# Sixteen-head context attention, re-pipelined over batches, with heads accumulated in channel order

### What does this kernel compute?

```python
# layer 1 (L2 has projections and a key mask, L3 projections and an additive mask)
scores = jnp.einsum('bqhd,bkhd->bhqk', q, k)             # 16 heads of 8 channels, 256 x 256
scores = jnp.where(mask == 0, jnp.float32(-1e+20), scores)
attn = jax.nn.softmax(scores / jnp.float32(E ** 0.5), axis=3)
out = jnp.einsum('bhqk,bkhd->bqhd', attn, v).reshape(b, l, e)
out = out @ W_out.T + b_out
# layer 3, feed-forward part: causal attention
scores = jnp.where(causal, scores, jnp.float32(-1e+30))
p = jax.nn.softmax(scores, axis=-1)
```

### Which lines change?

`attend` is written anew. The buffers of stacked queries and keys go from two to four, each loaded whole up to three batches ahead. The maximum goes by a DMA into three more rows of the stacked queries, against rows of ones in the keys, in place of selection matmuls. Four heads write their values to four column groups of one bank, for four rounds that accumulate, with the other columns zero; a second set of value matmuls with columns of ones writes the row sums. So no copy and no placing follow, and the rows of the output weights are permuted to match. The split of the maxima is on GpSimd. The mask of pass A stays a matmul in `l1_xattn`; in `l3_xattn` and `l3_ffn` VectorE adds it while it takes the maximum. In `l3_ffn` half-empty blocks are cut to 128 columns. `layer_norm` clears the value buffer on GpSimd, and the loops over batches are unrolled.

```diff
@@ layer_norm, GpSimd
+                if clear is not None:
+                    nc.gpsimd.memset(clear, 0.0)
@@ attend
-            QS, KS = sb("QS", [P, 2, NG, S], BF16), sb("KS", [P, 2, NG, S], BF16)
+            QS, KS = sb("QS", [P, NP, NG, S], BF16), sb("KS", [P, NP, NG, S], BF16)
...
+                def place_max(n):
+                    sp.wait_ge(nm_kept, n + 1)
+                    for x in range(2):
+                        rows = slice(64 * x + KR, 64 * x + KB)
+                        sp.dma_start(QS[rows, n % NP, :, :], NMT[3 * NG * x:3 * NG * (x + 1), n % 2, :]).then_inc(m_placed, 16)
...
+                def pass_a(n, i):
...
+                    for t in range(2):
+                        keys = P if A.causal and t == 0 else S
+                        mm = nc.tensor.matmul(bankA[x][:, t * S:t * S + keys], QS[r, n % NP, g, t * P:(t + 1) * P], KS[r, n % NP, g, 0:keys], start=(t == 0), stop=(A.hide is None), skip_group_check=True)
+                    if A.hide is not None:
+                        mm = nc.tensor.matmul(bankA[x][:, :], C.identb[:, :], A.hide(n), start=False, stop=True, skip_group_check=True)
...
+                def pass_b(n, sl):
...
+                    for kt in range(2):
+                        q0 = P if A.causal and kt == 1 else 0
+                        for x in range(2):
+                            r = slice(64 * x, 64 * x + KB)
+                            mm = nc.tensor.matmul(bank[:, x, kt * S:(kt + 1) * S - q0], KS[r, p, sl, kt * P:(kt + 1) * P], QS[r, p, sl, q0:S], start=(kt == 0), stop=plain, skip_group_check=True)
...
-                            mm = nc.tensor.matmul(bank[:, x, t * S:(t + 1) * S], sel[r, 2 * sl + x, :], NMT[r, p, :], start=False, stop=True, skip_group_check=True)
...
+                def values(n, q):
...
+                    for sums in range(2):
+                        for kt in range(2):
+                            q0 = P if A.causal and kt == 1 else 0
+                            for j in range(4):
+                                left = C.VZ[:, 2 * n + kt, P * q + 32 * j:P * q + 32 * j + 32] if sums == 0 else ones[:, 24 - HD * q:56 - HD * q]
+                                out = bankO[32 * j:32 * j + 32, sums * S + q0:(sums + 1) * S]
+                                mm = nc.tensor.matmul(out, left, PT[:, (2 * q + j // 2) % 4, j % 2, kt * S:(kt + 1) * S - q0], start=(sums == 0 and kt == 0 and q == 0), stop=(q == 3 and kt == 1), skip_group_check=True)
+                    mm.then_inc(pv_done, 1)
...
-                            mm = nc.tensor.matmul(bankT[:, k * S:(k + 1) * S], place[:, 2 * half + g, k, :], OH[:, half, g, :], start=(half == k == g == 0), stop=(half == g == 1), skip_group_check=True)
...
+                for n in BATCHES:
+                    values(n - 1, 2)
+                    pass_a(n + 1, 5)
+                    pass_a(n + 1, 6)
+                    values(n - 1, 3)
+                    pass_a(n + 1, 7)
+                    pass_b(n, 0)
...
+                    pass_b(n, 7)
+                    pass_a(n + 2, 3)
+                    turn_max(n + 1)
+                    pass_a(n + 2, 4)
...
+                    if A.seen is None:
+                        last = nc.vector.tensor_reduce(mx[:, n % 2, :, x, g], bankA[x].rearrange("p (t k) -> p t k", t=2), AX.X, ALU.max)
+                    else:
+                        for t in range(2):
+                            keys = P if A.causal and t == 0 else S
+                            last = nc.vector.tensor_tensor_reduce(seen[:, x, t, 0:keys], bankA[x][:, t * S:t * S + keys], A.seen(n)[:, t, 0:keys], 1.0, -3e38, ALU.add, ALU.max, accum_out=mx[:, n % 2, t, x, g:g + 1])
...
-                    nc.scalar.activation(PT[:, sl % 2, :, :, :].rearrange("p x t s -> p x (t s)"), bankB[sl % 2], ACT.Exp, scale=A.scale).then_inc(p_ready, 1)
+                    nc.scalar.activation(PT[:, sl % 4, :, 0:SPAN], bankB[sl % 2][:, :, 0:SPAN], ACT.Exp, scale=A.scale).then_inc(p_ready, 1)
-                def keep_out(n, half):
...
@@ l1_xattn (the other stages likewise)
-        layer_norm(nc, C, C.HT)
+        layer_norm(nc, C, C.HT, clear=C.VZ[:, :, :])
...
+            A.hide = lambda b: A.MQ[:, b, :, :].rearrange("p t s -> p (t s)")
@@ l3_xattn
+            A.causal, A.hide = False, None
+            A.seen = lambda b: A.MF[:, :, :]
```

More of the change, by code:

```diff
@@ L785, in split_parts, with value_columns @@
     run_stage(nc, ["hi", "rest1", "mid", "rest2", "lo", "stored"], body)
+def value_columns(C, n, q=None):
+    spread = C.VZ[:, n, :].rearrange("p (q r) -> p q r" if isinstance(n, int) else "p n (q r) -> p n q r", q=4)
+    if q is not None:
+        return spread[:, :, q, 0:P].rearrange("p n (j d) -> p n j d", j=4)[:, :, :, 0:HD]
+    return spread[:, :, 0:P].rearrange("p q (j d) -> p q j d", j=4)[:, :, :, 0:HD]
 def attend(nc, C, A):
     KR = ROWS + (1 if A.key_mask is not None else 0)
+    KB = KR + 3
@@ L797, in attend @@
     LOADS = 4 * sum(n for _, n, _, _ in STACK) + (2 if A.key_mask is not None else 0)
[L798 to L803, removed]
+    NP = 4
+    SETS = 2 if A.key_mask is not None else 1
+    SPAN = P + S if A.causal else 2 * S
@@ L818, in body @@
+            seen = sb("seen", [P, 2, 2, S])
+            neg, nr = sb("neg", [P, 2, 2, NG]), sb("nr", [P, 2, 2, NG])
+            nm = sb("nm", [P, 2, 2, 3, NG], BF16)
+            NMT = sb("NMT", [6 * NG, 2, S], BF16)
+            PT = sb("PT", [P, 4, 2, 2 * S])
+            ones = sb("sum_cols", [P, 56])
+            rec, oT = sb("rec", [P, S]), sb("oT", [P, S])
             block = s.enter_context(nc.Block())
@@ L822, in body @@
             bankO, bankT = C.ps[6], C.ps[7]
-            NMP = bankA[0][:, 0:S // 2].bitcast(BF16)
+            NMP = bankT[:, S:S + S // 2].bitcast(BF16)
+            known = lambda n: 0 <= n < B
+            BATCHES = range(-3, B + 3)
             @block.sync
             def _(sp):
[L827 to L842, removed]
-                    if A.key_mask is not None:
[L844 to L854, removed]
@@ new lines, in load @@
+                def load(n):
+                    p = n % NP
+                    parts = lambda w: C.qk_parts[w, :, :, n * S:(n + 1) * S].rearrange("k (g x d) t -> x k d g t", x=2, d=HD)
+                    sp.wait_ge(ones_set, SETS * (p + 1))
+                    sp.wait_ge(half_set, SETS * (p + 1))
+                    if n >= NP:
+                        sp.wait_ge(b_ready, 8 * (n - NP) + 8)
+                    for s0, count, qp, kp in STACK:
+                        for x in range(2):
+                            for k in range(count):
+                                rows = slice(64 * x + HD * (s0 + k), 64 * x + HD * (s0 + k + 1))
+                                sp.dma_start(QS[rows, p, :, :], parts(0)[x][qp]).then_inc(stacked[p], 16)
+                                sp.dma_start(KS[rows, p, :, :], parts(1)[x][kp + k]).then_inc(stacked[p], 16)
+                    if A.key_mask is not None:
+                        for x in range(2):
+                            sp.dma_start(KS[64 * x + ROWS:64 * x + ROWS + 1, p, :, :], A.key_mask(n)).then_inc(stacked[p], 16)
@@ new lines, in place_max @@
+                def place_max(n):
+                    sp.wait_ge(nm_kept, n + 1)
+                    for x in range(2):
+                        rows = slice(64 * x + KR, 64 * x + KB)
+                        sp.dma_start(QS[rows, n % NP, :, :], NMT[3 * NG * x:3 * NG * (x + 1), n % 2, :]).then_inc(m_placed, 16)
+                load(0)
+                load(1)
+                place_max(0)
+                load(2)
+                for n in range(B):
+                    if n + 3 < B:
+                        load(n + 3)
+                    if n + 1 < B:
+                        place_max(n + 1)
@@ new lines, in _, with turn_max, project @@
+            @block.tensor
+            def _(pe):
+                def pass_a(n, i):
+                    if not known(n):
+                        return
+                    g, x = i // 2, i % 2
+                    if i == 0:
+                        pe.wait_ge(stacked[n % NP], 16 * LOADS * (n // NP + 1))
+                    if 16 * n + i >= 2:
+                        pe.wait_ge(a_max, 16 * n + i - 1)
+                    r = slice(64 * x, 64 * x + KR)
+                    for t in range(2):
[3 more added lines that the diff above has]
+                        mm = nc.tensor.matmul(bankA[x][:, :], C.identb[:, :], A.hide(n), start=False, stop=True, skip_group_check=True)
+                    mm.then_inc(a_ready, 1)
+                def turn_max(n):
+                    if not known(n):
+                        return
+                    pe.wait_ge(nm_ready, n + 1)
+                    if n >= 1:
+                        pe.wait_ge(nm_kept, n)
+                    if n >= 2:
+                        pe.wait_ge(added, n - 1)
+                    for t in range(2):
```

(218 more changed lines are left out.)

320 lines of the change are left out of this document (77 added, 243 removed).

### Where does the old version spend its time?

The page is one execution under the profiler, slowest core; times in us unless marked ns, Lnnn a source line. Parts: engine busy times, 40 slices in busy tenths (PEclk is TensorE's granted clock), DMA queues, the critical chain, the costliest instruction groups (busy, mean ns, idle before and its releaser), DMA issues. The chain is left out here.

```text
span 4724.8 us, 71694 instructions
## 1 busy us (share of the span) xinstructions
PE 3782.6 (80%) x22866; PEld 2297.9 (49%) x22866; DVE 2910.2 (62%) x7820; ACT 2276.9 (48%) x5144; POOL 1339.6 (28%) x913
## 2 busy tenths in 40 slices
PE   4952992377899699789969988996998499939978
PEld 3730330133577377557737755773775134313445
DVE  4456448654787588678758867875886433364433
ACT  1011331133687488568738866884886222223321
POOL 0000000000564366256526634652663000000000
PEclk6555996688899899999989999998999799969989
DMA  0001100110000000000000000000000100011000
GB/s 19 0 5 63 30 15 5 43 35 24 21 5 5 26 5 5 21 8 5 5 25 5 4 22 8 5 5 25 4 5 3 46 22 20 7 50 30 17 27 9
DMA packets 134485, 80.46 MB, mean 17 GB/s; under 512 B 57834, under 2 KB 125304, under 8 KB 134140
## 3 DMA queue, kind: packets, MB, share of 16 engines
q1 hardware_dynamic: 134140, 76.22, 5.6%
HBM read 56.12 MB, written 13.64 MB: 15 GB/s over the span
## 5 line engine op out<-in xcount | busy, mean ns | idle before, releaser
L1642 PE MATMUL psum<-Wqkv,xs 128*128 128x512 f32 x1152 | 634.5, 639 | 97.2 <-DVE xs L1757 64.9
L994 DVE TENSOR_REDUCE mx<-psum 128x2 f32<-128x512 f32 x512 | 332.9, 688 | 520.4 <-PE psum L891 427.0
L1865 POOL TENSOR_TENSOR t<-qk,TB 128x512 f32<-128x512 f32 x384 | 568.2, 1501 | 58.1 <-ACT sqk L1892 58.1
L1815 DVE CUSTOM_DVE_ANT_0 sml<-psum,win,nrq 128x160 f32<-128x160 f32 (+1 forms) x1536 | 471.6, 363 | 179.9 <-PE psum L1666 177.4
L1944 ACT ACTIVATE el<-sml,nml 128x160 f32<-128x160 f32 (+1 forms) x1536 | 510.0, 408 | 51.3 <-DVE nml L1815 49.6
L1062 ACT ACTIVATE PT<-psum 128x1024 f32<-128x1024 f32 x256 | 261.6, 1024 | 491.4 <-PE psum L913 491.3
L1870 POOL TENSOR_TENSOR t<-t,t 128x1024 f32<-128x1024 f32 x192 | 458.2, 2386 | 16.2 <-DVE t L1767 1.2
L1688 PEld LDWEIGHTS psum<-VV,pO 128*128 128x128 f32 x3072 | 379.2, 192 | 57.2 <-issue 37.3
L1688 PE MATMUL psum<-VV,pO 128*128 128x65 f32 x3072 | 389.1, 270 | 6.6 <-ACT pO L1959 6.1
L1873 POOL TENSOR_TENSOR t<-t,rt 128x512 f32<-128x512 f32 x192 | 205.7, 1072 | 659.7 <-DVE rt L1780 659.2
L145 POOL TENSOR_TENSOR xc<-xc,y 128x512 f32<-128x512 f32 x64 | 92.6, 1467 | 934.3 <-ACT y L159 934.3
(11 more groups left out here) (473 smaller groups left out, 7121.4 us busy)
## 6 DMA issues: line engine op xcount, KB each, us to landing
qk_parts<-parts SPq DMA_DIRECT2D x24, 512.0 KB, 2.6
QS<-qk_parts SPq DMA_DIRECT2D x768, 16.0 KB
KS<-qk_parts SPq DMA_DIRECT2D x768, 16.0 KB
Wqkv<-in_L_ffn_Wqkv_dram SPq DMA_DIRECT2D x18, 512.0 KB, 4.5
VP<-VV SPq DMA_DIRECT2D x192, 32.5 KB, 1.9
Wo<-in_L_ffn_Wo_dram SPq DMA_DIRECT2D x6, 512.0 KB, 6.3
mi<-in_mask_Bx1xSxS_ik_dram SPq DMA_DIRECT2D x1, 2048.0 KB
place<-in_head_places_dram SPq DMA_DIRECT2D x4, 512.0 KB, 4.4
```

The source lines that it names most:

```text
L994: nc.vector.tensor_reduce(mx[:, :, h], bankA[h % 2][:, :].rearrange("p (t k) -> p t k", t=2), AX.X, ALU.max).then_inc(a_max, 1)
L1642: nc.tensor.matmul(F[:, :], xs[:, u // 2 % 2, u % 2 * P:(u % 2 + 1) * P], Wqkv[:, w:w + CH], start=True, stop=True).then_inc(p_full, 1)
L1815: last = nc.vector.tensor_tensor_reduce(sm[:, c % 2, k, 0:W], SC[c % 2][:, hh, x * W:(x + 1) * W], win[:, u % 2, 0, KW - W:KW], nrq8[:, u ...
L1865: nc.gpsimd.tensor_tensor(t2[:, :, H, d * H2:(d + 1) * H2], qk[:, :, H, (1 - d) * H2:(2 - d) * H2], TB[:, u % 2, :, d * H2:(d + 1) * H2].u ...
```

### How fast was the old version?

| what | value |
|---|---|
| median of three runs | 4734.22 us (4730.59 to 4735.69) |
| profiled execution, its time | 4726.6 us |
| its span | 4724.8 us |
| PE, PEld, DVE, ACT, POOL busy | 80%, 49%, 62%, 48%, 28% |
| maximum of one head, L994 on DVE | 688 ns, 512 times |
| exponential of two heads, L1062 on ACT | 1024 ns, 256 times |
| value matmuls, L928 on PE | 393 ns, 2048 times |

### Faster or slower?

Run time went down by 5.1%.

The changed kernel took 4489.96 us (4484.86 to 4493.68) against 4732.41 us (4725.55 to 4735.69) in the same job, 242 us less: a ratio of 0.9489 with a 95% interval of 0.9472 to 0.9505. Its profiled execution spans 4483.0 us.

What follows compares the result with a forecast made beforehand. TensorE was taken to set the pace of the four attention stages. Step savings of 0.1 + 0.7 + 1.2 + 1.1 = 3.1 us, times 64, make 200 us; about 10 us return, giving 4,545 us, range 4,480 to 4,710 us.

Steps and rivals of the forecast that it cites:

- the selection matmuls: Attention stages: matmuls that add the maximum go, about 0.25 us a step net off TensorE.
- the placing: Attention stages: placing of heads goes, 1.95 us a batch with its round trip through ScalarE, 0.35 us a step.
- TensorE bounds the stages, so its work decides: Four context-attention stages: TensorE sets the pace, its groups following each other without a hole at full clock inside a step.
- Four column groups overlap as two did, so doubled value products cost no more, 1.1 us a step: Value products: row sums double the matmuls, but four column groups overlap, so values stay near 1.1 us a step.
- The rival: Column groups overlap only in twos: doubled value products cost about 0.95 us more a step, near 4,775 us; slower given 0.16.
- The third stage, 5.0 to 3.8 us a step: `l3_xattn`: a step of two heads falls from 5.0 to about 3.8 us, 1.2 us less.
- the masks: Maximum's mask matmuls, 0.27 us each, leave TensorE: six a step (1.6 us) in stage three, two (0.54 us) in four.
- lost overlap: The maximum's score matmuls lose the overlap of two heads, costing 0.25 us a step.
- The fourth stage, 3.33 to 2.2 us: `l3_ffn`: a step falls 1.1 us; VectorE has room for masks, and causality drops a quarter of the columns.
- The first stage, 3.33 to 3.2 us: `l1_xattn`: a step of two heads falls from 3.33 to about 3.2 us, 0.1 us less.
- Deep loads remove the waits of stage two, 2.97 to 2.3 us: `l2_xattn`: loads four batches deep remove its waits; a step falls from 2.97 to about 2.3 us, 0.7 us less.
- Clearing and filling give back 10 us: Clearing the value buffer and filling the pipeline return about 10 us of the gain.

### Why was the prediction right, and where its sizes were off?

The main cause is that TensorE, which sets the pace of the four attention stages, has less to do per step of two heads and does not have to stand at the ends of batches. It is shown by putting parts back one at a time into the changed kernel (4489.96 us). With the third stage's mask of the maximum on TensorE again, the kernel took 4592.19 us, 102 us more; that stage, from its first score matmul to its last exponential, took 313.8 us in place of 216.3, which is 97.5 of the 117.2 us that it had gained. With the scores for the maximum (pass A) no longer five heads ahead of their batch, the kernel took 4609.6 us, 120 us more. With the value matmuls in pairs of heads it took 4579.1 us, 89 us more. With the causal stage's blocks uncut it took 4515.24 us, 25 us more. These do not add up to the gain: the lead of pass A only keeps a hole away that a group of placing matmuls had covered before (3878.14 to 3879.97 us, shown below).

No run put the selection matmuls, the placing or the two load buffers back; what they were worth is read from the traces. The unrolled loops are no rival in three stages: before the change TensorE was busy 205.96 of 206 us in the first, 305.00 of 305 us in the third and 205.96 of 206 us in the fourth.

Point by point:

- **TensorE bounds the stages, so its work decides.** Held. The first stage's TensorE was busy 205.96 of 206 us before and 185.77 of 189 us after; putting one mask back on it in the third stage cost 97.5 us, against the 92 us that 6 x 0.24 us x 64 steps make.
- **Four column groups overlap as two did, so doubled value products cost no more, 1.1 us a step.** Held, and better: the group of four heads takes 1.87 us, 0.93 us a step. The Trainium skill, "TensorE: Matmul & The Clock Gate", Part 3, says that outputs in different 32-partition slices run at the same time; the trace agrees, with 16 value records in 0.89 us. The trace of the kernel before already held this: at the end of a batch the values of two steps, four heads, took 1.01 us (3877.13 to 3878.14 us, shown below), where two heads took 0.99 us.
- **The rival: groups overlap only in twos, 0.95 us more a step, 4,775 us.** Four did overlap, so it did not come. Its price was too high too for an order in pairs: that cost 0.45 us a step, 2.76 us a group of four heads, since TensorE started the second pair's values beside the first pair's sums, and the kernel was still 155 us faster than before.
- **The third stage, 5.0 to 3.8 us a step.** Right direction, mis-sized: 4.77 to 3.02 us by the stretch, 1.75 us gained where 1.2 was foreseen. The step that failed is the addition. The terms that the prediction names for this stage are 1.6 us for the masks, 0.25 for the selection and 0.35 for the placing, less 0.25 for lost overlap and 0.04 for the values: 1.9 us, and not 1.2. The trace agrees with 1.9 us. From one turn of the maxima to the next, a batch of eight steps, it took 40.55 us before (3879.97 to 3920.52) and takes 25.46 us now (3828.30 to 3853.76), 5.07 and 3.18 us a step; the stretch shows less since no pass A runs beside its last batch. The end of a batch before, with the start of the next turn:

```profile
3877.13 1.08 PE L928 MATMUL psum<-PT,VB 128*32 128x256 f32 x16
3878.14 1.99 PE L944 MATMUL psum<-o_heads,place 128*128 128x256 f32 x8
3879.97 0.27 PE L934 MATMUL psum<-identb,nm 128*128 128x128 bf16 x2
3880.09 1.95 PE L944 MATMUL psum<-o_heads,place 128*128 128x256 f32 x8
3881.96 0.39 PE L906 MATMUL psum<-QS,KS 48*128 48x256 bf16 x4
...
3920.52 0.28 PE L934 MATMUL psum<-identb,nm 128*128 128x128 bf16 x2
```

  and the turns after:

```profile
3828.30 0.29 PE L892 MATMUL psum<-identb,nm 128*48 128x128 bf16 x2
...
3853.76 0.29 PE L892 MATMUL psum<-identb,nm 128*48 128x128 bf16 x2
```

  Single terms were off on both sides. The masks measured 1.40 us a step. The placing is two groups a batch, 3.7 us or 0.46 us a step; the prediction had counted one group, 1.95 us. The lost overlap is about 0.14 us, an estimate, what is left when the other terms are taken from 1.89 us: with no mask matmul behind them the maximum's scores ran beside pass B's, six matmuls in 0.54 us.
- **The fourth stage, 3.33 to 2.2 us.** 3.24 to 2.16 us, as foreseen in size. But VectorE had less room than was said: TensorE waits 10.5 us there for its maxima, and the mean granted clock fell from 0.99 to 0.86.
- **The first stage, 3.33 to 3.2 us.** 3.23 to 2.95 us by the stretch; from turn to turn 27.29 and 25.87 us a batch, 3.41 and 3.23 us a step. The 0.18 us gained is near the 0.13 foreseen, but by luck in part, as the terms named make 0.3 us. The placing gave 0.46 us where 0.35 was said, and the lost overlap took 0.44 us where 0.25 was said: scores and masks of two maxima took 0.85 us before (525.73 to 526.58) and take 1.29 us now (568.18 to 569.47). No hole took the placing's place. Without the lead of pass A this stage took 222.8 us, more than the 206.5 us before the change. The prediction did not name that condition.
- **Deep loads remove the waits of stage two, 2.97 to 2.3 us.** They did for the most part (20.4 us of waiting for the key bias before, 5.1 us after), but the step measured 2.90 to 2.43 us. What failed is that a new wait was not counted. TensorE now waits 18.6 us there for VectorE's maxima, the longest time 2.1 us, where VectorE's one reciprocal of 256 columns, 1.75 us, stands between two maxima; before, it was two of 128 columns, 0.95 us each. VectorE in one batch of that stage (start, us, engine, line, operation):

```profile
1039.78 1.75 DVE L1010 RECIPROCAL rec<-psum 128x256 f32<-128x256 f32 x1
...
1041.90 2.68 DVE L999 TENSOR_REDUCE mx<-psum 128x2 f32<-128x512 f32 x4
```

and TensorE at the same time:

```profile
1042.64 0.28 PE L878 MATMUL psum<-KS,QS 49*128 49x256 bf16 x1 [2.11 <-DVE mx L999]
...
1044.45 1.94 PE L932 MATMUL psum<-PT,VZ 128*32 128x256 f32 x16
1046.16 1.93 PE L932 MATMUL psum<-PT,sum_cols 128*32 128x256 f32 x16
1048.03 0.39 PE L878 MATMUL psum<-KS,QS 49*128 49x256 bf16 x1
```

  After the hole of 2.11 us the value group takes 3.58 us (1044.45 to 1048.03) at a granted 0.50, and the stage's mean clock is 0.81 (0.90 before). This is read from the trace; no run moved the reciprocal.
- **Clearing and filling give back 10 us.** The delay came, the filling did not. In front of the first two stages VectorE waits 3.64 and 5.92 us for GpSimd, which clears first; before, it had no such wait, and the stretches from the last exponential, or from the start, to the first score matmul grew by 4.0 and 5.9 us. The first of these waits:

```profile
398.58 3.41 DVE L129 TENSOR_TENSOR tt<-xc,tt 128x512 f32<-128x512 f32 x2 [3.64 <-POOL xc L147]
```

  GpSimd stood for 7 us between its clearing and its multiplication there, for no reason that the trace shows, so that the clearing is the cause is not shown. The filling, from first score matmul to first exponential, took 24.7, 20.9, 28.2 and 24.8 us in the four stages before and takes 27.8, 20.8, 23.2 and 17.6 us now, 9 us less together.

The sum foreseen was 3.1 us over the four steps, 200 us; measured 3.57 us, 228 us. The third stage's 0.55 us more outweighed the second's 0.2 us less. With 1.9 us for the third stage, as its own terms make, the sum foreseen would have been 3.84 us, 246 us.

### What carries over to other kernels?

Read a stage's pace by the distance between starts of TensorE's groups, and price a change by what leaves that chain: a mask that VectorE can add while it reads the scores anyway was worth nearly 100 us in one stage. When work that covered a round trip (maximum, split, turn, copy) is taken away, give the trip a lead, or the hole takes the gain back. Then look at the engine that took the work: one long instruction among its short ones makes the next hole.

### What did the runs show of the hardware beyond expectation?

- TensorE did not keep the program's order between column groups. In the run with pairs, values of the second pair started at 565.32 us, while sums of the first pair, earlier in the program, started at 565.53 us; the group took 2.76 us.
- A hole of 2.1 to 2.7 us in TensorE was followed by a granted clock of 0.50, that is 1.2 GHz, and value groups of 3.25 and 3.58 us in place of 1.87. So with its slow group such a hole cost 1.5 to 1.8 times what it lasted. In the causal stage a hole of 1.85 us was followed by 0.50 with cut blocks, and one of 1.67 us with full blocks was not. The Trainium skill, "TensorE: Matmul & The Clock Gate", Part 1, says that the clock is throttled by default, that activity releases it, and that it stands at half or full rate; the trace agrees, with 0.50 inside such a group and 1.00 in dense stretches of the same stages.
